# Moving sums, expert scaling and a causal mask between engines in an eight-layer network

### What does this kernel compute?

```python
# first layer: causal attention, 16 heads of 8, 4 key/value heads
scores = jnp.tanh(scores / CAP) * CAP
scores = jnp.where(causal[None, None], scores, -jnp.inf)
probs = jax.nn.softmax(scores, axis=-1)
...
# sixth and eighth layer: for each token, attention among its 16 heads
att = jnp.einsum('bthd,btgd->bthg', q, k) / np.sqrt(HD)
att = jax.nn.softmax(att, axis=-1)
out = jnp.einsum('bthg,btgd->bthd', att, v).reshape(b, t, D)
x = x + (out @ Wo + bo)
h2 = _rmsnorm(x, gamma2)
gate = jax.nn.softmax(h2 @ Wg + bg, axis=-1)            # 8 experts
combined = jnp.einsum('btd,edf,bte->btf', h2, We, gate)
return x + combined
```

### Which lines change?

For the first token tile TensorE sums all sixteen value products, and the halving remains for the second tile. Of the four expert rounds the second and the fourth are scaled by VectorE, four experts in one instruction with a broadcast gate. The causal mask moves from GpSimd, two heads at a time, to VectorE, four heads at a time. The tables of the order are new.

```diff
+GATED_ON_DVE = (1, 3)
 SCORES_ON_PE = (0, 1)
-HALVED = (0, 1)
+HALVED = (1,)
...
 ORDER = dict(
-    pe=("01010123230011232200110313222330300001010100000012012030000001230120111000001112123123100001111122222300"
...
+    pe=("01010231230110323200230111223323000001010100100001230102130011000011120130310012000311111000021221322132"
...
# value sums wait for the mask by quads
-                    pe.wait_ge(*after(L + ("masked" if causal else "summed"), 2 * m))
+                    if causal:
+                        pe.wait_ge(*after(L + "masked", m))
+                    else:
+                        pe.wait_ge(*after(L + "summed", 2 * m))
...
# a_layer, VectorE; the loop over pairs on GpSimd goes
+                    tri = K("causal")[:, 0:P].unsqueeze(1).unsqueeze(1).broadcast_to([P, 4, TT, P])
+                    for quad in range(QUADS):
+                        yield 25 + 4 * quad + 4
+                        e.wait_ge(*after("a_exp", 4 * (quad + 1) // EXP_HEADS))
+                        n = 4 * quad % RING
+                        v = PR[:, n:n + 4, :].rearrange("p j (t k) -> p j t k", t=TT)[:, :, :, 0:P]
+                        e.tensor_tensor(v, v, tri, ALU.mult).then_inc(sem("a_masked"), 1)
...
# g_layer, ScalarE
                     for r in range(2 * TT):
+                        if r in GATED_ON_DVE:
+                            continue
                         yield 41 + 1.5 * r
...
# g_layer, VectorE, behind the gate
+                    for k, r in enumerate(GATED_ON_DVE):
+                        yield 41 + 1.5 * r
+                        if k == 0:
+                            e.wait_ge(*after(L + "gate"))
+                        e.wait_ge(*after(L + "experts", r + 1))
+                        e.tensor_tensor(gated[:, r, :, :], ps[:, BANK + 1, :].rearrange("p (e f) -> p e f", e=4),
+                                        small[:, 3, 4 * r:4 * r + 4].unsqueeze(2).broadcast_to([P, 4, P]), ALU.mult).then_inc(sem(L + "scaled"), 1)
```

More of the change, by code:

```diff
@@ L112 @@
-    pool=("012300112233000011002210013311221133222233330011220000001001331122112211222233333333"),
-    sp=("00010112212323330000121112022123333300000011112112222233333300112233"))
+    pe=("01010231230110323200230111223323000001010100100001230102130011000011120130310012000311111000021221322132"
+        "21311322133331123112132222223323333223222233333222233333010210312300112300120120313120021031232133223323"
+        "00000000101010010100011212110112121012100220232303203210230300100132230312031300303210313013011123110120"
+        "30200312321121302113200122221302111320333231230223220301311333230120322221301333301120232100332112032013"
+        "00232103131222321131112323233322222333300003000010100010011020111010201102000203011020303011310122120212"
+        "21331113131033121322101233321201320230321322321320323231230212331312313200003223002131022323123330113101"
+        "22212022123303001300130003023113102112301013221223130031123022023323312131132233002022323330001001100211"
+        "321233112212133023220032003030310111011122201222000301033103023130321123112311132223323222233333"),
@@ new lines @@
+    act=("01001110231332203200230110112232233030000010101001101201302130100101302103012312212132132213131323232322"
+        "23233223233301012323010012130001123230220103131020223131322330000000100101010011101012310123023212321321"
+        "23010213232032123003330012123223130113001102200030320120020131332210311311212211113223232323222333223033"
+        "03312132003000001111011112202232332312323330020011311020210132023103032230312110030100020002213103013230"
+        "110111120212130322323232323223133131120323232310020031011100211322230132323312323"),
@@ new lines @@
+    dve=("10230101230020113000101010100121223331102222323233231330013201021313223230102132301000101010001111012301"
+        "22212322223030023331310132030103101202320031311112323222332002300300200130011000010001011103011212112112"
+        "12211232312123333223233323323233323222333000000000000100111011111111020121203033211222322220323032133323"
+        "30103000000320102011230000030021111312111113101113122111222203322122022220233332333202323230033332133330"
+        "01001100000301020101013121121210131123131302211220230231233231323232123231000303030202001110133212112133"
+        "21301322222222020033313023033010301231101131110032222022322333133312300000311122131132003002220223333300"
+        "10111012232231313200100313022030202303111101211111022233232302020020103230330311101113112322222321332333"
+        "32323"),
@@ L115 @@
+    pool=("0312001122330011233200001100112002133122331122332233"),
+    sp=("00010112212332330100011122223303312300001112100223211333223310102233"))
 PE_ONCE = """
@@ L155 @@
     act_exp=[("a_exp", HEADS // EXP_HEADS), ("b_exp", HEADS)],
-    pool_pairs=[("a_masked", HEADS // 2), ("b_summed", HEADS // 2)],
-    dve_heads=[("b_row_max", HEADS)],
+    pool_pairs=[("b_summed", HEADS // 2)],
+    dve_heads=[("a_masked", QUADS), ("b_row_max", HEADS)],
     pe_experts=[("g1_experts", 2 * TT), ("g2_experts", 2 * TT)],
-    act_gated=[("g1_gated", 2 * TT), ("g2_gated", 2 * TT)],
+    act_gated=[("g1_gated", 2 * TT - len(GATED_ON_DVE)), ("g2_gated", 2 * TT - len(GATED_ON_DVE))],
+    dve_gated=[("g1_scaled", len(GATED_ON_DVE)), ("g2_scaled", len(GATED_ON_DVE))],
     pe_chunk=[("s_chunk", CHUNKS - 2)],
@@ L629, in a_layer @@
                     yield from pool_split_k(e, 14, L, 32)
[L630 to L638, removed]
                 if eng == "sp":
@@ L1168, in g_layer, with wait_gated @@
                     ins.then_inc(sem(L + "logits"), 1)
+                    def wait_gated(r):
+                        on_dve = sum(i <= r for i in GATED_ON_DVE)
+                        if r in GATED_ON_DVE:
+                            e.wait_ge(*after(L + "scaled", on_dve))
+                        else:
+                            e.wait_ge(*after(L + "gated", r + 1 - on_dve))
                     for r in range(2 * TT + 1):
@@ L1175, in g_layer @@
                             else:
-                                e.wait_ge(*after(L + "gated", r))
+                                wait_gated(r - 1)
                             e.matmul(ps[:, BANK + 1, :], xn[:, t * P:(t + 1) * P], W("g_e", quad * 4 * P, (quad + 1) * 4 * P), start=True, stop=True)\
@@ L1181, in g_layer @@
                             if r == 2 * TT:
-                                e.wait_ge(*after(L + "gated"))
+                                wait_gated(r - 1)
                             t = (r - 1) // 2
@@ L1213, in g_layer @@
                     for r in range(2 * TT):
+                        if r in GATED_ON_DVE:
+                            continue
                         yield 41 + 1.5 * r
-                        if r == 0:
+                        if r == min(set(range(2 * TT)) - set(GATED_ON_DVE)):
                             e.wait_ge(*after(L + "gate"))
```

### Where does the old version spend its time?

One profiled execution on the slowest core, in us unless ns is written; L12 is line 12 of the kernel. 1 busy time (PEld: TensorE's weight loads), 2 busy tenths in 40 slices (PEclk: granted clock), 3 DMA queues, 4 the chain that ended last, 5 costly groups with the idle time before them and its releaser, 6 DMA issues.

```text
span 599.2 us, 15590 instructions; the slowest of 8 cores (590.9 to 599.2 us)
## 1 busy us (share of the span) xinstructions
PE 500.2 (83%) x6776; PEld 338.8 (57%) x6776; DVE 358.1 (60%) x861; ACT 329.5 (55%) x690; POOL 120.3 (20%) x96
## 2 busy tenths in 40 slices
PE   6757777985797998977866697999999899899895
PEld 3422344661453443555645575877777677687673
DVE  4690000489795757476526547579667588699630
ACT  3457999750457575742150022216778987834564
POOL 9924767111136542300000000000000000000000
PEclk9755899896699998985589676999999999989999
DMA  7465000044503001112101100000000000000000
GB/s 183 150 146 119 2 2 1 2 103 117 98 3 94 16 5 19 21 23 39 21 4 22 21 4 3 1 3 2 1 0 2 0 1 2 0 2 9 1 10 18
DMA packets 33872, 18.99 MB, mean 32 GB/s; under 512 B 19148, under 2 KB 32652, under 8 KB 32972
## 3 DMA queue, kind: packets, MB, share of 16 engines
q1 hardware_dynamic: 33804, 18.00, 13.5%
HBM read 11.18 MB, written 6.72 MB: 30 GB/s over the span
## 4 chain that ended last, share of the span: by engine, by line
PE 50%; ACT 15%; DVE 15%; DMA 11%; issue 6%; SPq 2%; POOL 1%; ACTq 0%; DVEq 0%
PE ps L1147 10%; PE ps L899 6%; PE ps L1157 4%; PE ps L1177 4%; DMA bands<-q_out 4%; PE ps L478 4%; ACT arena L494 3%; DVE arena L793 3%; PE ps L1193 3%; ACT bands L1220 3%; DVE bands L1107 2%; PE ps L451 2%; ACT arena L501 2%; PE ps L342 2%; DMA row_sb<-rows_dram 2%
## 5 line engine op out<-in xcount | busy, mean ns | idle before, releaser
L1147 PE MATMUL ps<-bands,const_sb 128*128 128x256 f32 x256 | 65.9, 411 | 5.4 <-DVE bands L1107 5.2
L451 PE MATMUL ps<-bands 128*128 128x256 bf16 (+1 forms) x256 | 47.1, 284 | 18.5 <-ACT arena L494 9.3
L1220 ACT ACTIVATE bands<-ps,eps,small 128x128 f32<-128x128 f32 x128 | 47.8, 456 | 26.6 <-PE ps L1177 15.4
L1147 PEld LDWEIGHTS ps<-bands,const_sb 128*128 128x128 f32 x256 | 51.4, 206 | 16.1 <-DVE bands L1107 7.9
L503 ACT ACTIVATE arena<-ps,eps 128x512 f32<-128x512 f32 x64 | 42.7, 684 | 24.6 <-PE ps L451 24.4
L815 POOL TENSOR_TENSOR arena<-arena 128x512 f32<-128x512 f32 x32 | 40.7, 1290 | 72.5 <-PE ps L478 41.7
L899 PE MATMUL ps<-arena,bands 32*32 32x16 f32 (+1 forms) x1984 | 32.8, 200 | 24.6 <-issue 14.6
L899 PEld LDWEIGHTS ps<-arena,bands 32*32 32x32 f32 x1984 | 26.1, 118 | 39.4 <-issue 23.5
L638 POOL TENSOR_TENSOR arena<-arena,const_sb 128x512 f32<-128x512 f32 x32 | 39.8, 1270 | 28.1 <-ACT arena L501 28.1
L793 DVE TENSOR_REDUCE arena<-ps 128x2 f32<-128x512 f32 x64 | 40.9, 685 | 6.8 <-PE ps L746 6.5
L451 PEld LDWEIGHTS ps<-bands 128*128 128x128 bf16 x256 | 17.7, 101 | 48.3 <-ACT arena L494 18.4
(11 more groups left out here) (268 smaller groups left out, 1008.8 us busy)
## 6 DMA issues: line engine op xcount, KB each, us to landing
bands<-q_out SPq DMA_DIRECT2D x8, 384.0 KB, 5.4
w_sb<-weights_dram SPq DMA_DIRECT2D x1, 2284.0 KB, 17.7
q_out<-arena SPq DMA_DIRECT2D x8, 192.0 KB, 2.4
bands<-k_out SPq DMA_DIRECT2D x4, 384.0 KB, 5.4
const_sb<-consts_dram SPq DMA_DIRECT2D x1, 1360.0 KB, 10.2
q_out<-arena SPq DMA_DIRECT2D x8, 128.0 KB, 2.2
k_out<-arena SPq DMA_DIRECT2D x4, 192.0 KB, 2.3
x<-x_dram_in SPq DMA_DIRECT2D x4, 128.0 KB, 3.9
```

What stands on the lines that cost most here:

```text
L451: ins = pe.matmul(ps[:, BANK, t * SEQ:(t + 1) * SEQ - lo], KX[:, hk, t * P:(t + 1) * P], QX[:, h, lo:SEQ], start=True, stop=True)
L1147: ins = e.matmul(half(t), K("ident"), products[t][:, d * SEQ:(d + 1) * SEQ], start=(k == 0 and d == 0), stop=(d == HD - 1), skip_group_che ...
L1220: ins = e.activation(gated[:, r, n, :], ps[:, BANK + 1, n * P:(n + 1) * P], ACT.Identity, bias=ZERO, scale=small[:, 3, expert:expert + 1])
```

### How long did it take before?

| | |
|---|---|
| runs | 600.3, 602.36, 602.42 us |
| the profiled execution, its time | 600.93 us |
| its span on the slowest core | 599.2 us (cores 590.9 to 599.2) |
| TensorE matmuls / weight loads | 500.2 us (83%) / 338.8 us (57%) |
| VectorE / ScalarE / GpSimd busy | 358.1 us (60%) / 329.5 us (55%) / 120.3 us (20%) |
| granted clock, mean of each core | 0.882 to 0.904 |
| chain that ended last | TensorE 50%, ScalarE 15%, VectorE 15%, DMA 11%, issue 6% |

### What did the forecast say?

The prediction took TensorE to bound the expert layers and ScalarE to pace the masked attention. New sums less mask, halving, tail and idle time, 14.3 - 3.8 - 2.3 - 3.3 - 9, gave -4.1 us: 598 us, range 588 to 610.

### What happened to the run time?

New time over old: 1.0296, so slower.

The changed kernel takes 619.86 us (median) against 602.04 us before: a ratio of 1.0296, 95% interval 1.0267 to 1.0325, so it is slower by 2.7 to 3.3%. Ratios and intervals leave out runs in which one die ran longer at a lower granted clock, such as one of 650.07 us of the changed kernel. The profiled execution took 619.77 us, with a span of 618.0 us on the slowest core (611.6 to 618.0) and a mean granted clock of 0.861 to 0.872 (0.882 to 0.904 before).

A forecast was written before the change was run, and what follows sets the result against it.

The forecast's parts named there:

- What bounds the expert layers: Both expert layers: TensorE sets the limit, busy 21.00 of 21 us where the first expert layer ends.
- The price of the sums: Value sums on TensorE: eight more cost 1.78 us, for four lanes in two layers 14.3 us.
- The 9 us of sums that TensorE's idle time would take in: Expert layers: TensorE's waits of 5.2 and 5.2 us absorb 9 us of new sums, a guess within those bounds.
- The halving in the chain: VectorE's halving of the value products stands in the chain twice; dropping it saves 2.3 us.
- The mask, 3.8 us: Masked attention at the start: six GpSimd masks, 7.45 us, become three on VectorE, 3.6 us; 3.8 us less.
- The shorter rounds of the tail: Tail, two lanes' scaling rounds strictly in turn: four move to VectorE, each 0.82 us shorter, saving 3.3 us.
- The strongest way to the other side: TensorE has no room, 14.3 us paid but for masks and tail, ending at 610 us; chance of slower 0.27.

### Why was the prediction wrong?

The prediction was 598 us, with a range of 588 to 610 us; the time is 619.86 us, outside it and on the other side. The main cause is what the prediction itself named as the strongest way to lose: TensorE has no room for the new sums. With these sums alone moved to TensorE, in the order of the kernel before (the old order, below), the kernel took 619.4 us against 602.56 us, nearly the loss of the whole change. The step that failed is the 9 us of sums that TensorE's idle time was to take in; of the further 9.4 us for the halving, the mask and the tail nothing could be shown either. Without these four terms the prediction's sum is a loss of 14.3 us, and all three edits in the old order, each moved piece put in where its counterpart had run, lost 13.7 us.

This is shown for the old order. In the changed kernel, with its new tables (the new order), the loss is made up otherwise: on the mean of the eight cores the span grew by 18.8 us, of which TensorE's busy time is 9.7 us and its idle time 9.1 us.

- **What bounds the expert layers: right.** TensorE was said to be the limit, from a window in which it is busy 21.00 of 21 us. With the sums alone moved to TensorE, in the old order, the ratio to the kernel before is 1.0272 (1.0201 to 1.0344), and about the same, 1.0269, when VectorE keeps all its halvings beside them.
- **The price of the sums: right in size.** Eight more sums for each of four lanes in two layers were put at 14.3 us; on one core the group of value sums grew from 32.9 to 46.7 us, by 13.8 us. The cost in the kernel's time was somewhat more, 16.8 us: TensorE's idle time did not shrink but grew by 3.3 us on the mean of the eight cores.
- **The 9 us of sums that TensorE's idle time would take in: wrong, and the largest miss.** With the sums alone moved, the idle time went from 98.5 to 101.8 us on the mean of the eight cores. Idle time that ends on a wait can only be filled with work that is ready then and that the fixed order has there. The prediction had two waits of 5.2 us each (for VectorE's score products and for ScalarE's scaling) and took nearly all of it as room, while the window beside them, from 409 to 430 us, showed none. In the changed kernel these two waits did go down, to 0.5 and 0.1 us, but the idle time of the whole span rose to 107.6 us, since TensorE stands idle for 38.5 us between 260 and 380 us where it had been 27.2 us.
- **The halving in the chain, 2.3 us: wrong.** With the new sums and all the halvings kept (the upper products are then added twice, which changes the result and not the amount of work on TensorE) the kernel took 618.26 us, a ratio of 1.0269 where the sums alone had 1.0272. A piece that shows in the chain is not worth its length if another engine is about to be as late.
- **The mask, 3.8 us: not found.** With all three edits in the old order the last lane ended the first layer at 125.3 us for 125.4 on the mean of the eight cores, and the third at 268.4 for 267.0. The mask alone was not run.
- **The shorter rounds of the tail, 3.3 us: wrong.** With the scaling alone changed the kernel took 603.84 us, a ratio of 1.0025 (0.9999 to 1.0050). The price was right: a scaling takes 0.69 us for 1.51, and the last lane's four rounds took 9.4 us for 10.9. But they began later: with that edit the last lane ended the seventh layer at 535.4 us for 531.3 on the mean of the eight cores, so the time was spent before the tail.
- **The strongest way to the other side, 610 us: the right mechanism, mis-sized.** It still kept the credits of mask and tail, 7.1 us, which turned out to be nothing that a run could show; all three edits in the old order took 616.25 us, about 3 us less than the sums alone, and each ratio lies within the interval of the other.
- **The tables: not priced.** The prediction gave the new order no term. The same edits take 616.25 us in the old order and 619.86 us in the new, 3.6 us more, but this is not a constant of the order, and their intervals touch. The new tables end the first layer of all four lanes within 3 us, where they had been 45 us apart, and the balance of the engines turns. From 260 to 380 us, where the fifth layer has many small matmuls, TensorE's busy time on the slowest core fell from 91.66 to 80.26 of 120 us, at a granted clock of 0.54 for 0.72. Later all lanes form value products together, and VectorE is busy 19.33 of 20 us. There the sums on TensorE pay: with the first tile's halving given back to VectorE and eight sums fewer on TensorE for each lane and layer, in the new order, the kernel took 629.37 us, 9.5 us more. So the sums cause the loss in the old order, and how the changed kernel's 17.8 us divide between the sums and the tables has no single answer.

The windows from 260 to 380 us, on the slowest core of each: the kernel before, all edits in the old order, and the changed kernel. TensorE's busy time is the first number with a count, the granted clock the third from the end.

```profile
260.00:380.00 120.00, 91.66 (x3074) 68.79 (x3066) 65.82 (x192) 26.94 (x61) 0.00 (x0) 0.72 0.09 15
```

```profile
260.00:380.00 120.00, 89.94 (x3094) 67.37 (x3094) 65.65 (x193) 27.07 (x61) 0.00 (x0) 0.73 0.09 16
```

```profile
260.00:380.00 120.00, 80.26 (x3405) 66.20 (x3405) 51.99 (x165) 20.89 (x47) 0.00 (x0) 0.54 0.11 18
```

The order, and not the edits, changes this stretch: with the old order it is as before, and with the work of the kernel before in the new order TensorE was busy 77.69 of 120 us at a clock of 0.56. Between the two levels of 1.2 and 2.4 GHz, a mean of 0.54 means that nearly all of it ran at the lower one, and 0.72 that a little more than half did. What TensorE ran there also differs: 3352 records of the fifth layer's small matmuls and 15 of the sixth layer's score sums in the changed kernel, 2924 and 40 before.

The Trainium skill, "Perfetto Trace Analysis", section "Optimization Strategy", says that a kernel's most contended engine can change from regime to regime and that interleaving such regimes can help. The traces agree: staggered lanes laid one lane's dense layers over another's sparse ones, and lanes in step undo that, with 80.26 us of TensorE in those 120 us instead of 91.66. What running in step costs by itself was not isolated, as the tables differ in all their details.

By the Trainium skill, "VectorE: DVE Perf Modes", section "The TRN2 errata — SBUF-src ops pay a fixed extra latency per instruction", a float32 `tensor_tensor` addition of N elements takes (N+151)/0.96 ns. Taken over to the products here, that is an estimate of 1,224 ns for a mask of four heads and 691 ns for a scaling. The trace agrees, with 1,224 and 688 ns, also where one operand is a broadcast and the other lies in PSUM.

### What carries over to other kernels?

Before a full engine is given work to relieve another, look at its busy time in the very stretch where the new work falls: here, at 21.00 of 21 us, all of it was paid while the order stayed, and the idle time elsewhere, in short waits, took in nothing. A wait that a new order removes can come back in another stretch, so the idle time is to be counted over the whole span. Credits for engines that do not set the pace, summed from pieces of the chain, should be struck out together when the main term goes against them. The worth of moving work depends on the order in which lanes meet: here the same move cost 16.8 us in the old order, with staggered lanes, and saved 9.5 us in the new one, with lanes in step.

### What did the runs show of the hardware that was not expected?

With the lanes in step, the stretch of many small matmuls ran at a granted clock of 0.54 to 0.64 over 120 us on the eight cores, where staggered lanes had 0.69 to 0.73.

An operand in PSUM cost a scaling of 512 elements nothing visible: 688 ns, beside 690 ns for a product of two operands in SBUF; both have a broadcast operand. Nor did a broadcast cost the mask anything: the halving of the kernel before, without a broadcast, and the mask of the changed kernel, with one, take the same (ns min/median/max).

```profile
L1279 DVE TENSOR_TENSOR bands<-bands x16: 1202/1222/1226, 360.9 to 571.8; 128x1024 f32<-128x1024 f32 x16
```

```profile
L632 DVE TENSOR_TENSOR arena<-arena,const_sb x16: 1217/1225/1227, 50.6 to 100.0; 128x1024 f32<-128x1024 f32 x16
```
